# Shared gate and up products of five sequences moved from the steps and the end of the attention stage into its drain

**Trace summary.** One profiled execution on the slowest core, in us unless ns is written; L12 is line 12 of the kernel. 1 busy time (PEld: TensorE's weight loads), 2 busy tenths in 40 slices (PEclk: granted clock), 3 DMA queues, 4 the chain that ended last, 5 costly groups with the idle time before them and its releaser, 6 DMA issues.

```text
span 771.9 us, 21603 instructions
## 1 busy us (share of the span) xinstructions
PE 719.7 (93%) x8216; PEld 612.5 (79%) x8216; DVE 565.8 (73%) x2038; ACT 445.7 (58%) x1078; POOL 367.9 (48%) x432
## 2 busy tenths in 40 slices
PE   9899999999999999999998773999999999999994
PEld 7778778888888888888886562888888888887761
DVE  4356578898889888988898885566666666666497
ACT  2665575676666666666764330666666666665144
POOL 0112114434543563356334774455555555566584
PEclk9999999999999999999999985999999999999997
DMA  7422132333443344334211434788888888772898
GB/s 265 146 96 83 64 104 81 134 118 105 151 139 120 110 151 129 128 112 151 86 50 71 147 135 147 254 279 271 266 275 277 279 289 283 255 239 103 358 421 323
DMA packets 69354, 138.83 MB, mean 180 GB/s; under 512 B 10881, under 2 KB 41089, under 8 KB 67202
## 3 DMA queue, kind: packets, MB, share of 16 engines
q1 hardware_dynamic: 56386, 102.17, 40.1%
q0 software_dynamic: 12864, 35.28, 12.3%
HBM read 89.53 MB, written 47.87 MB: 178 GB/s over the span
## 4 chain that ended last, share of the span: by engine, by line
PE 79%; DVE 12%; issue 3%; POOL 2%; DMA 1%; ACT 1%; SPq 0%; POOLq 0%; DVEq 0%
PE banks L629 14%; PE banks L359 11%; PE banks L649 7%; PE banks L432 4%; PE banks L465 4%; PE banks L409 4%; PE banks L456 3%; PE banks L400 3%; PE banks L446 3%; PE banks L541 3%; PE banks L568 3%; PE banks L417 3%; PE banks L581 3%; PE banks L521 2%; PE banks L507 2%
## 5 line engine op out<-in xcount | busy, mean ns | idle before, releaser
L1467 POOL DMA_INDIRECT y<-yb_tile,idcol_tile x140 | 134.1, 958 | 105.3 <-DVE yb_tile L1306 99.8
L629 PE MATMUL banks<-spots_tile 128*128 128x128 f32 x1024 | 136.6, 277 | 0.0
L629 PEld LDWEIGHTS banks<-spots_tile 128*128 128x128 f32 x1024 | 125.7, 193 | 0.3 <-ACT spots_tile L853 0.2
L1306 DVE SCALAR_TENSOR_TENSOR yb_tile<-banks,spots_tile 128x256 f32<-128x256 f32 x140 | 67.8, 484 | 79.3 <-PE banks L649 51.3
L987 ACT ACTIVATE spots_tile<-w_expert_tile 128x512 f32 x128 | 79.8, 623 | 21.6 <-issue 21.5
L1444 POOL DMA_INDIRECT routed<-row_tile,idx_tile x64 | 62.5, 977 | 61.2 <-PE banks L478 45.6
L1419 POOL TENSOR_TENSOR rs_tile<-ve_tile,half_neg_tile 128x2 f32<-128x2 f32 x16 | 11.1, 693 | 143.1 <-DVE ve_tile L1095 143.1
L649 PE MATMUL banks<-w_expert_tile,spots_tile 128*128 x256 | 78.2, 388 | 0.6 <-DVE spots_tile L1293 0.6
L975 ACT ACTIVATE spots_tile<-banks 128x128 f32<-128x128 f32 x140 | 38.8, 277 | 63.2 <-PE banks L629 56.8
L1438 POOL DMA_INDIRECT routed<-row_tile,idx_tile x64 | 61.7, 964 | 27.6 <-issue 18.8
L359 PE MATMUL banks<-const_tile,spots_tile 128*128 128x128 f32 x292 | 59.0, 281 | 5.6 <-DMA spots_tile<-routed 5.0
(11 more groups left out here) (257 smaller groups left out, 1785.7 us busy)
## 6 DMA issues: line engine op xcount, KB each, us to landing
w_early_tile<-w_expert SPq DMA_DIRECT2D x48, 384.0 KB
spots_tile<-routed SPq DMA_DIRECT2D x128, 129.0 KB, 3.7
w_expert_tile<-w_expert SPq DMA_DIRECT2D x16, 768.0 KB, 4.6
w_expert_tile<-y SPq DMA_DIRECT2D x12, 1024.0 KB, 15.8
cT_tile<-ctxT SPq DMA_DIRECT2D x16, 384.0 KB, 3.0
routed<-zrow_tile SPq DMA_DIRECT2D x16, 258.0 KB, 3.5
xT_tile<-xT SPq DMA_DIRECT2D x16, 256.0 KB, 2.9
x_sb_tile<-x SPq DMA_DIRECT2D x16, 256.0 KB, 3.1
```

The source lines that it names most:

```text
L629: m = e.matmul(o[:, h * P:(h + 1) * P], wgu[s % WG][:, k * D + h * EI:k * D + (h + 1) * EI], xbT[s % 2][:, k * P:(k + 1) * P], start=k == ...
L1306: e.scalar_tensor_tensor(yb[s % YS][:, :], bank[6 + s % 2][:, 0:D], rowsb[s % ROWS][:, D:D + 1], rowsb[s % ROWS][:, 0:D], ALU.mult, ALU.ad ...
L1467: e.indirect_dma_start(y, bass.IndirectOffsetOnAxis(ap=idcol[n % ROWS][:, :], axis=0), yb[n % YS][:, :], None).then_inc(SEM[f"st_y{n % YS} ...
```

**Timings so far.**

| what | value |
|---|---|
| time, median of 3 runs | 779.84 us (779.7 to 781.21) |
| the profiled execution's own time | 773.72 us |
| its span | 771.9 us |
| mean granted TensorE clock | 0.977 |
| busy TensorE, weight loads | 719.7 us (93%), 612.5 us (79%) |
| busy VectorE, ScalarE, GpSimd | 565.8 (73%), 445.7 (58%), 367.9 us (48%) |
| chain that ended last | PE 79%, DVE 12%, issue 3%, POOL 2% |

**Computes.**

```python
x = layernorm(x + attn(x))          # 256 queries x 256 keys per sequence; weights from sigmoid, tanh and relu of q.k
x = layernorm(x + xattn(x, ctx))    # 16 heads, blocks of 64 tokens
x = layernorm(x + ffn(x))           # below

def ffn(tokens):                    # 4096 tokens
    scores = sigmoid(tokens @ router_weight.T)
    topk_idx = grouped_top4(scores + bias)          # 2 of 4 groups, then 4 of 32 experts
    topk_w = scores[topk_idx] / sum * 2.5
    mixed = sum_k topk_w[k] * (down[e] @ (silu(gate[e] @ t) * (up[e] @ t)))   # e = topk_idx[k], inner width 128
    shared = (silu(tokens @ shared_gate.T) * (tokens @ shared_up.T)) @ shared_down.T   # inner width 256
    return mixed + shared
```

**Change tried.** The shared gate and up products of sequences 9, 10 and 11 leave the steps. Their transposed tokens (`x2T`) are stored to a DRAM tensor `kept` and loaded back, after the last cross attention, into buffers that are then free. The products of these three and of sequences 14 and 15 run in the drain, on TensorE between the table products and behind them, in other banks; ScalarE's tanh, VectorE's two passes and the stores of these five follow in the same order (`AFTER` is 9, 10, 11, 14, 15). In step 17, rank and key of sequence 13 come before the spread product and its multiplication, and GpSimd takes the root of the last normalization after the first of sequence 13's scatters instead of after its fourth. The expert stage's first products wait for the shared hidden states of 14, then 16, sequences.

```diff
@@ -350,6 +351,20 @@
 
 
         LAST = nseq - 1
+        HELD = tuple(range(nseq - 4 - 3, nseq - 4))
+        IN_TURN = [i for i in range(LAST - 1) if i not in HELD]
+        AFTER = [*HELD, LAST - 1, LAST]
+        PLACE = {i: n for n, i in enumerate(IN_TURN + AFTER)}
+        GATE_BANK = {i: (2, 4, 2, 4, 5)[n] for n, i in enumerate(AFTER)}
+        UP_BANK = {i: (3, 6, 3, 6, 3)[n] for n, i in enumerate(AFTER)}
+        held_x2T = {i: (num, xc2[0], xc2[1])[n] for n, i in enumerate(HELD)}
+
+        def inner_done(i):
+
+            return sum(j <= i for j in IN_TURN)
+
+        def x2T_of(i):
+            return held_x2T.get(i, x2T[i % 2])
 
         def live(i):
...
@@ -561,25 +577,34 @@
             m.then_inc(SEM["p_router"], 1)
 
         def pe_gate(e, i):
-            after(e, SEM["a_vo"], min(i + 5, nseq))
-            after(e, SEM["v_ve2"], min(i + 2, nseq))
+            if i in GATE_BANK:
+                after(e, SEM["a_vo"], nseq)
+                after(e, SEM["v_ve2"], nseq)
+                after(e, SEM["v_h1"], PLACE[i] - 1)
+                if i in HELD:
+                    e.wait_ge(SEM[f"ld_x2T{HELD.index(i)}"], 16)
+            else:
+                after(e, SEM["a_vo"], min(i + 5, nseq))
+                after(e, SEM["v_ve2"], min(i + 2, nseq))
             for b in range(DK):
                 for k in range(DK):
-                    m = e.matmul(bank[2 if i == LAST else 6][:, b * S:(b + 1) * S], w_shared_in[:, k, 0 * P + b * P:1 * P + b * P],
-                                 x2T[i % 2][:, k, :], start=k == 0, stop=k == DK - 1)
+                    m = e.matmul(bank[GATE_BANK.get(i, 6)][:, b * S:(b + 1) * S],
+                                 w_shared_in[:, k, 0 * P + b * P:1 * P + b * P],
+                                 x2T_of(i)[:, k, :], start=k == 0, stop=k == DK - 1)
             m.then_inc(SEM["p_sg"], 1)
 
         def pe_up(e, i):
-            if i < LAST - 1:
+            if i in UP_BANK:
+                e.wait_ge(SEM["a_v"], nseq)
+                after(e, SEM["v_hs"], PLACE[i] - 1)
+            else:
                 e.wait_ge(SEM["a_sc"], i + 2)
-                after(e, SEM["v_hs"], i)
-            else:
-                e.wait_ge(SEM["a_v"], nseq)
-            o = bank[{LAST - 1: 3, LAST: 4}.get(i, 7)]
+                after(e, SEM["v_hs"], inner_done(i - 1))
+            o = bank[UP_BANK.get(i, 7)]
             for b in range(DK):
                 for k in range(DK):
                     m = e.matmul(o[:, b * S:(b + 1) * S], w_shared_in[:, k, 2 * P + b * P:3 * P + b * P],
-                                 x2T[i % 2][:, k, :], start=k == 0, stop=k == DK - 1)
+                                 x2T_of(i)[:, k, :], start=k == 0, stop=k == DK - 1)
             m.then_inc(SEM["p_su"], 1)
 
         def pe_rank(e, i):
...
@@ -607,12 +635,17 @@
             e.matmul(bank[1][0:1, TABLE:TABLE + FULL], nblk[:, 0:1], past[:, 0:FULL], start=True, stop=True)
             e.matmul(bank[1][0:1, TABLE + FULL:2 * TABLE], nblk[:, 1:2], past[:, FULL:TABLE], start=True, stop=True)\
                 .then_inc(SEM["p_tab"], 1)
+            pe_up(e, AFTER[2])
             e.wait_ge(SEM["v_adr"], 1)
             e.matmul(bank[7][:, 0:FULL], c("ones", 1), tab[:, 3, 0:FULL], start=True, stop=True)
             for q in range(4):
                 m = e.matmul(bank[7][q * QR:(q + 1) * QR, FULL:FULL + GROUPS], c("ones", 1)[:, 0:QR],
                              tab[:, 3, FULL + q:TABLE:4], start=True, stop=True)
             m.then_inc(SEM["p_tab"], 1)
+            pe_gate(e, AFTER[3])
+            pe_up(e, AFTER[3])
+            pe_gate(e, AFTER[4])
+            pe_up(e, AFTER[4])
 
         def pe_xbT(e, s):
             e.wait_ge(SEM[f"ld_row{s % ROWS}"], loads(s))
...
@@ -804,36 +837,37 @@
                     pe_av1(e, t)
                 if live(t - 2):
                     pe_av2(e, t - 2)
+                if t == nseq + 1:
+                    pe_rank(e, t - 4)
                 if live(t - 2):
                     pe_spread(e, t - 2)
                 if live(t - 1):
                     pe_q(e, t - 1)
-                if live(t - 4):
+                if live(t - 4) and t <= nseq:
                     pe_rank(e, t - 4)
                 if live(t - 2):
                     pe_out2(e, t - 2)
             pe_x2T(e, LAST - 1)
             pe_router(e, LAST - 1)
             pe_up(e, LAST - 2)
-            pe_gate(e, LAST - 1)
-            pe_up(e, LAST - 1)
+            pe_gate(e, AFTER[0])
             pe_x2T(e, LAST)
             pe_rank(e, LAST - 1)
             pe_router(e, LAST)
-            pe_gate(e, LAST)
-            pe_up(e, LAST)
+            pe_up(e, AFTER[0])
             pe_rank(e, LAST)
             pe_counts(e)
             pe_tables(e)
             e.wait_ge(SEM["ld_we"], 16 * nseq)
 
             e.wait_ge(SEM["v_tab"], 1)
-            e.wait_ge(SEM["v_hs"], nseq)
             w = values(mybir.EngineType.PE, 1, 0)
             pe_xbT(e, 0)
             pe_xbT(e, 1)
+            e.wait_ge(SEM["v_hs"], nseq - 2)
             pe_gu(e, 0)
             pe_xbT(e, 2)
+            e.wait_ge(SEM["v_hs"], nseq)
             pe_gu(e, 1)
             for s in range(BLOCKS):
                 if s + 3 < BLOCKS:
...
@@ -961,9 +997,10 @@
                 .then_inc(SEM["a_sc"], 1)
 
         def act_gates(e, i):
-            e.wait_ge(SEM["p_sg"], i + 1)
-            after(e, SEM[f"st_hs{i % 2}"], 16 * (i // 2))
-            e.activation(hs[i % 2][:, :, :].rearrange("p a b -> p (a b)"), bank[2 if i == LAST else 6][:, :], ACT.Tanh, scale=0.5)\
+            n = PLACE[i]
+            e.wait_ge(SEM["p_sg"], n + 1)
+            after(e, SEM[f"st_hs{n % 2}"], 16 * (n // 2))
+            e.activation(hs[n % 2][:, :, :].rearrange("p a b -> p (a b)"), bank[GATE_BANK.get(i, 6)][:, :], ACT.Tanh, scale=0.5)\
                 .then_inc(SEM["a_hg"], 1)
 
         def act_xbT(e, s):
...
@@ -1031,19 +1068,21 @@
                     act_v(e, t)
             act_x2T(e, LAST - 1)
             act_sc(e, LAST - 1)
-            act_gates(e, LAST - 1)
             act_row(e, LAST - 1)
             act_norm2(e, LAST)
             act_x2T(e, LAST)
             act_sc(e, LAST)
-            act_gates(e, LAST)
             act_row(e, LAST)
+            for i in AFTER[0:3]:
+                act_gates(e, i)
             e.wait_ge(SEM["v_tab"], 1)
             e.wait_ge(SEM["ld_we"], 16 * nseq)
             w = {}
             act_wgu(e, 0, w)
+            act_gates(e, AFTER[3])
+            act_wgu(e, 1, w)
+            act_gates(e, AFTER[4])
             act_xbT(e, 0)
-            act_wgu(e, 1, w)
             act_xbT(e, 1)
             act_gb(e, 0)
             act_wgu(e, 2, w)
...
@@ -1196,14 +1235,17 @@
             m.then_inc(SEM["v_msel"], 1)
 
         def vec_hs1(e, i, ch):
-            e.wait_ge(SEM["a_hg"], i + 1)
-            f = hs[i % 2][:, :, :].rearrange("p a b -> p (a b)")
-            e.scalar_tensor_tensor(f, f, 1.0, bank[2 if i == LAST else 6][:, :], ALU.add, ALU.mult).then_inc(SEM["v_h1"], 1)
+            n = PLACE[i]
+            e.wait_ge(SEM["a_hg"], n + 1)
+            f = hs[n % 2][:, :, :].rearrange("p a b -> p (a b)")
+            e.scalar_tensor_tensor(f, f, 1.0, bank[GATE_BANK.get(i, 6)][:, :], ALU.add, ALU.mult).then_inc(SEM["v_h1"], 1)
 
         def vec_hs2(e, i, ch):
-            e.wait_ge(SEM["p_su"], i + 1)
-            f = hs[i % 2][:, :, :].rearrange("p a b -> p (a b)")
-            e.scalar_tensor_tensor(f, f, 0.5 * TOPK, bank[{LAST - 1: 3, LAST: 4}.get(i, 7)][:, :], ALU.mult, ALU.mult).then_inc(SEM["v_hs"], 1)
+            n = PLACE[i]
+            e.wait_ge(SEM["p_su"], n + 1)
+            e.wait_ge(SEM["v_h1"], n + 1)
+            f = hs[n % 2][:, :, :].rearrange("p a b -> p (a b)")
+            e.scalar_tensor_tensor(f, f, 0.5 * TOPK, bank[UP_BANK.get(i, 7)][:, :], ALU.mult, ALU.mult).then_inc(SEM["v_hs"], 1)
 
         def vec_key(e, i, ch):
...
@@ -1247,6 +1289,7 @@
             ch(e.scalar_tensor_tensor(order[:, :], over[:, :], 64.0, c("minus", E), ALU.mult, ALU.add))
             e.tensor_scalar(place[:, 0:E], ident[0:E, 0:E], order[:, 0:1], None, ALU.mult).then_inc(SEM["v_place"], 1)
             e.tensor_scalar(rows_full[:, :], place[:, E:E + 1], float(P), None, ALU.mult)
+            vec_hs1(e, AFTER[0], ch)
             e.wait_ge(SEM["p_tab"], 2)
             ch(e.tensor_scalar(above[:, :], bank[7][0:E, 8:8 + E], order[:, 0:1], None, ALU.is_gt))
             ch(e.tensor_reduce(rank[:, :], above[:, :], AX.X, ALU.add))
...
@@ -1254,6 +1297,7 @@
             ch(e.scalar_tensor_tensor(nblk[:, 1:2], rank[:, :], float(FULL), over[:, :], ALU.is_ge, ALU.mult))
             ch(e.tensor_scalar(some[:, :], nblk[:, 1:2], 1.0, None, ALU.min))
             e.tensor_tensor(nblk[:, 0:1], place[:, E + 1:E + 2], some[:, :], ALU.subtract).then_inc(SEM["v_nblk"], 1)
+            vec_hs2(e, AFTER[0], ch)
             e.wait_ge(SEM["p_tab"], 3)
             ch(e.tensor_copy(upto[:, :], bank[7][0:E, 1:3]))
```

(70 more changed lines are left out.)

**Effect.** The edit cost 0.75% of the run time.

The changed kernel takes 784.69 us (median of 6 runs, 784.2 to 786.09), the kernel before on the same chip 780.06 us (778.39 to 781.21). The ratio is 1.0075, with a 95% interval of 1.0054 to 1.0096: slower, by 5.8 us of 780 by the ratio.

The account below looks back on a forecast made before the run. TensorE was taken to bound the steps, with VectorE right behind and taking over. Sum: 9 us lost in the drain, 6.5 gained in the steps, perhaps 0.5 by a warmer clock: +2, 782 us, range 777.5 to 787.

Parts of the forecast that it names:

- The direction and the time: Whole kernel: slower by 2 us, 782 us, range 777.5 to 787; chances faster 0.2, same 0.25, slower 0.55.
- The steps, 6.5 us to be gained: Steps losing products of sequences 9 to 11: 8.65 us of TensorE removed, 6.5 us arrive before VectorE becomes the limit.
- The drain, 9 us to be lost: Drain: first row load waits behind all five postponed stores; products end near 485, experts start near 489 instead of 480.
- The sooner keys and root: Step 17 and drain: scatters, keeping GpSimd until about 475 either way, no longer decide, so sooner keys and root gain little.
- A warmer clock: TensorE's clock, no place named in the sum: perhaps 0.5 us gained by its being warmer.

**Why the prediction was right and wrong.**

- **The direction and the time.** Forecast: 782 us, slower, between 777.5 and 787, because the drain loses more than the steps gain. Measured: 784.69 us, ratio 1.0075. That holds. The forecast loss of about 2 us is less than half of the measured one, and the term that was mis-sized is the gain in the steps: 6.5 us forecast; 2.66 us came in steps 13 to 15, and step 16 lost 3.41.
- **The steps, 6.5 us to be gained: this step failed.** The prediction took 8.65 us of TensorE's products out of full steps and let 6.5 arrive before VectorE would become the limit. The trace shows 2.66 us in steps 13 to 15. With the products, passes and stores of sequences 9 to 11 left out of the kernel before and nothing added elsewhere, the kernel took 778.14 us, only 2.3 us less by its ratio of 0.9970. The 2.66 us are close to what VectorE itself lost there, five passes of 0.59 us from one start to the next, 2.95 us. VectorE was already about as long as TensorE: in a step of the kernel before it waits only 1.6 us, for ScalarE's tanh, and with the products gone it still waits 1.3 to 1.6 us there; everything else of its 26 us is work, the gaps between some 78 short instructions, and 2.3 us of one instruction that stands still while GpSimd adds. With that instruction moved to ScalarE the 2.4 us fell on VectorE's next instruction, the step stayed at 24.85 us, and TensorE waited 1.7 to 2.0 us for a later result of VectorE. That VectorE's list as a whole holds the steps is inferred from this; no run shortened it alone. The busy figure of 22.18 in 25 us, 89%, which the prediction did compare with the VectorE-bound tail, then meant hardly any room; the sum should have counted VectorE's passes and not TensorE's products.
- **The clock, not foreseen where it counted.** The last of the six products that were removed lies in the VectorE-bound step 16. The prediction gave it no value, but it was worth something where it stood: without it TensorE waits 4.04 us, the granted clock halves, and two groups behind the wait take 1.97 and 3.10 us instead of 1.09 and 1.89. That puts the step 2.03 us behind. A pause of TensorE of 1.44 us follows, and step 16 takes 23.20 us instead of 19.79. So the steps as a whole gave nothing (124.91 us against 124.15 from step 12 to step 17). With the products of 9 to 11 left out and that one product kept, step 16 took 20.89 us instead of the 23.24 without it, and the kernel 775.73 us instead of 778.14; the pause was still there, 0.89 us long. The Trainium skill, page "TensorE: Matmul & The Clock Gate", Part 1, says that the array's clock passes half of its pulses after TensorE has been idle and all of them once it is busy again; the rows agree, 0.51 after the wait and 1.00 later.
- **The drain, 9 us to be lost: right in its total.** The prediction said that SyncE would store the hidden states of all five sequences before it loads the first rows, that the products would end near 485 us, and the experts start near 489, against 479.95 before, counted with the steps unchanged. They ended at 485.5 and started at 490.20. The steps as a whole had changed by only 0.8 us, so the two can be compared, and from the start of step 17 to the first mixed block (the first with rows of several experts) the drain took 8.95 us longer. This is the main cause of the measured outcome: the products moved into the drain end late, and SyncE issues the first row load only behind the store of their last result. Two errors inside the sum cancelled, which was luck: the last rank came at 463.87 and not near 461, and the products behind it took 21.7 us and not 23.6. Loading the first six blocks of rows ahead of the last two stores, and nothing else, brought the kernel from 784.69 to 782.54 us, from a ratio of 1.0075 to 1.0035. It did not bring all of it, because the same queue asks for the first mixed block's weights after the row loads, and TensorE, which now reaches that block sooner, waited 2.82 us for them. Not foreseen, and not tested, was a wait of TensorE of 5.00 us for VectorE's routing of the last sequence, where the kernel before had products to do and waited 0.24; four pairs of products stand behind it.
- **The sooner keys and root, worth little: right.** With that part of the change undone, the kernel took 785.88 us, the ratio to before 1.0073 against 1.0075.
- **A warmer clock, 0.5 us to be gained: wrong, and small.** The first two blocks ran at the lower clock again, since TensorE waited 4.67 us for the rows: 5.14 us from the first transpose to the third block's products, 4.84 before. With the rows loaded sooner that stretch took 3.30 us.
- **What the account explains.** With the rows sooner, the keys and root as before, and the up product of sequence 11 kept in step 16 beside the one in the drain, the kernel took 780.07 us, the kernel before 780.03. By the medians these account for the loss. How the 5.8 us divide among them is known only roughly: 2.2 to 3.1 us for the order of the queue by the times, about 2 us for step 16 by the traces and 1.6 by times whose intervals overlap. The trace of this kernel is less clean than its time: its drain is still 3.8 us longer than before, with a wait of 3.53 us for weights in it, and what follows the drain 2.6 us longer, with the clock low behind that wait; its steps are 1.6 us shorter.
- **What stays open.** The two traces of the kernel before put the change 8.5 and 11.1 us behind, the times 5.8. The executions that were traced of the kernel before are faster than its median, and one trace of it, with one instruction in another form, had falls of the clock and a drain 4.8 us longer. That such falls also come untraced is likely from the mean granted clock, which is on record for 84 executions of the kernel before: the 18 with a mean of 0.970 or less have a median of 782.6 us, the 26 with 0.977 or more one of 777.9. Why the clock falls in some of them is not known. Nor was it tried what the drain takes when a pair of products is moved ahead of the wait of 5.00 us.

**What to carry to other kernels.**

Before taking work from a full engine, count what the same steps ask of the engine behind it: 89% busy in many short instructions can leave hardly any room, and then about that engine's own removed passes come back (2.66 us here, for 8.65 us of products removed). A product in the idle time of an engine-bound step can be worth more than it costs, if it keeps TensorE's clock up; look at the wait that its removal leaves and at the granted clock there. Moved work wants a place where its engine waits anyway: here four of five pairs stand behind a wait of 5.00 us that some of them might have filled, which was not tried. And where an issuing engine runs through one list, a store that waits for late work holds every load behind it: put the loads that the next stage needs ahead of it, and then look for the next one in the same list.

**What the runs showed of the hardware.**

- A VectorE instruction on 128x2 values took 2.30 us instead of 0.16 whenever GpSimd's two additions ran, and ended with the second of them (364.88 and 364.85 us). The additions are four GpSimd instructions back to back from 362.08 us, and it was held through all that were left, not only through the one under way. It did so with two SBUF operands and, against what was expected, with one operand and a constant (2.32 us); when it was moved away, the next one, 128x64 with one operand, took 2.45 us instead of 0.18. The Trainium skill, page "SBUF — State Buffer", section "SBUF: two separate sides", says that VectorE and GpSimd share one pair of ports, taken for a whole instruction, by VectorE when it has two SBUF inputs or runs in a 2-port mode. The trace agrees with such a lock where there are two operands. Which mode the one-operand form ran in was not seen.
- TensorE paused 1.03 to 1.66 us within a group of 64 small products in step 16 of the changed kernel, of four variants of it that lack the up product there too, and of the kernel before with the products left out; 0.80 and 0.89 us where the one product was kept; and not at all in the kernel before. No wait is shown for it.
- These pauses seem to go with the loading of TensorE's own program. Each of the eight ended 1.43 to 1.57 us after a 16 KB packet had landed in the queue that the pages list as instruction (in the changed kernel 417.02 to 418.29, and TensorE went on at 419.73). They stand at a fixed place of the program: after 24 of the 64 products, and after 15 where the kept product stands ahead of them in the list. Pauses of the same kind are in every trace, also of the kernel before (1.72 us, ended at 85.44, packet landed at 84.01). Up to the expert stage, all pauses above 0.25 us for which no wait is shown lie multiples of 256 instructions apart, to within one, in TensorE's list. In the changed kernel the 256 instructions ahead of the pause ran in 3.45 us, for many are small products; the 256 with the same numbers in the kernel before took 6.57. That TensorE ran out of loaded instructions is inferred from these times.
- The granted clock fell in other places in other executions of nearly the same order: in step 17 (430 to 436 us, 0.55) with the rows loaded sooner, and from 443 to 454 us (0.53) in the changed kernel.
